# Graph attention and a mixture of experts on one core: the scores of graphs 2 and 3 spread by transfers instead of pick products, with a new order of steps on four engines

### Which function is being tuned?

```python
x = x + tanh(g_xattn[0]) * xattn(ctx_512, layernorm(x), ...)        # two graph attention layers
xt = layernorm(x)
logits = tanh(xt @ Wg1.T) @ Wg2.T                                    # [1024, 8]
top_logits, top_idx = top_k(logits, 2)
scores = zeros_like(logits).at[rows, top_idx].set(softmax(top_logits))
h    = silu(einsum('td,ehd->teh', xt, Wup) + bup)                    # 8 experts, 128 hidden
down = einsum('teh,eoh->teo', h, Wdown) + bdown
x = x + tanh(g_ffn[0]) * einsum('te,teo->to', scores, down)
```

### Which lines change?

It has four parts.

1. **Graphs 2 and 3 have no pick products.** GpSimd copies their scores once more, as plain float32, into columns 64 to 71 of `score_parts`. After the transposes, ScalarE copies partitions 64 to 71 of the bank to `score_rows` (8 x 256). SyncE stores that to a scratch tensor in HBM (8 KB), waits for it to land, and loads it back with one row of 2048 numbers for all 128 partitions (`score_bc`, 1 MB). `dve_weigh` reads the scores from `score_bc` for steps 16 to 31. Picks remain for steps 0 to 15.
2. **The hits are found on VectorE.** After a graph's logits, two more instructions make `pool_same` (2 x 8 comparisons for each token); GpSimd multiplies and adds, 5 chained instructions where there were 9.
3. **Copies and banks.** The copy to `score_t` goes from VectorE to ScalarE. The gate product goes into bank `XT` instead of `ROUTE`, and the check's products into bank 3.
4. **New slots** for the steps of graphs 1 to 3, in tables by slot. The turned scores of graphs 0 to 3 were in slots 7, 14, 22 and 30, and are now in 6, 14, 20 and 26. Transposes were in 6, 12, 20; they are in 5, 13, 19. Gate products were in 8, 16, 24; they are in 8, 15, 21. The last `dve_finish` but one stays in slot 36, and the check's flag moves from slot 38 to 39.

```diff
-SCORE_PLACE = (7, 6, 6, 6)
-NORM_PLACE = (3, 2, 2, None)
+NORM_AT = {2: ((1, 0),), 3: ((1, 1),), 11: ((2, 0), (2, 1)), 16: ((3, 0),), 17: ((3, 1),)}
+XT_AT = {5: 1, 13: 2, 19: 3}
+GATE_AT = {8: 1, 15: 2, 21: 3}
+LOGITS_AT = {10: 1, 16: 2, 22: 3}
+DIFF_AT = {1: 0, 11: 1, 17: 2, 23: 3}
+SCORE_AT = {6: 0, 14: 1, 20: 2, 26: 3}
...
+            def score_out(run, b):
+                k = b - FIRST_SPREAD
+                sp.wait_ge(score_rows_rdy, run * (B - FIRST_SPREAD) + k + 1)
+                sp.dma_start(score_hbm[b][:].rearrange("a (e n) -> (a e) n", e=E),
+                             score_rows[ROW_AT:ROW_AT + E, k, :]).then_inc(score_st[b], 16)
+                sp.wait_ge(score_st[b], 16 * (run + 1))
+                sp.dma_start(score_bc[:, k, :, :].rearrange("p e n -> p (e n)"),
+                             score_hbm[b][:].broadcast_to([P, E * N])).then_inc(score_bc_ld[b], 16)
+
+            score_out(0, 2)
+            score_out(0, 3)
...
-            pool.wait_ge(lidx_rdy, C * (nb + 1))
-            link(nc.gpsimd.tensor_copy(lidx_f[:, r, 0:2], lidx[:, r, 0:2]))
-
             pool.wait_ge(lth_rdy, nb + 1)
...
-            for k in range(2):
-                for t in range(C * b, C * b + C):
-                    link(nc.gpsimd.tensor_scalar(hit[:, k, t, :], expert_no[:], lidx_f[:, t, k:k + 1], prob[:, k, t:t + 1],
-                                                 ALU.is_equal, ALU.mult), k == 1 and t == C * b + C - 1)
...
+            pool.wait_ge(same_rdy, run * (B - 1) + b)
+            link(nc.gpsimd.tensor_tensor(pool_hit[:], pool_same[:, r, :, :],
+                                         pool_prob[:].rearrange("p t (k a) -> p t k a", a=1).broadcast_to([P, C, 2, E]), ALU.mult))
+            link(nc.gpsimd.tensor_tensor(score[:, r, :], pool_hit[:, :, 0, :], pool_hit[:, :, 1, :], ALU.add))
...
+        def act_scores(act, run, b):
+            act.wait_ge(score_mm, run * B + b + 1)
+            if b >= FIRST_SPREAD:
+                nc.scalar.copy(score_rows[ROW_AT:ROW_AT + E, b - FIRST_SPREAD, :],
+                               bank[ROW_AT:ROW_AT + E, ROUTE, 0:N]).then_inc(score_rows_rdy, 1)
+            nc.scalar.copy(score_t[:, b, :], bank[:, ROUTE, 0:N]).then_inc(score_t_rdy, 1)
...
-                if PICK_LAG <= i < STEPS + PICK_LAG:
+                if PICK_LAG <= i < PICKED + PICK_LAG:
                     pe_pick(pe, run, i - PICK_LAG)
...
             dve.wait_ge(silu_rdy, n + 1)
-            dve.wait_ge(pick_mm, n + 1)
+            if b < FIRST_SPREAD:
+                dve.wait_ge(pick_mm, run * PICKED + k + 1)
+            elif e == 0:
+                dve.wait_ge(score_bc_ld[b], 16 * (run + 1))
+            weight = bank[:, PICK[n % 2], 0:N] if b < FIRST_SPREAD else score_bc[:, b - FIRST_SPREAD, e, :]
...
-            nc.vector.tensor_tensor(hid[:, n % 2, :], act_out(n), bank[:, PICK[n % 2], 0:N],
-                                    ALU.mult).then_inc(hid_rdy, 1)
+            nc.vector.tensor_tensor(hid[:, n % 2, :], act_out(n), weight, ALU.mult).then_inc(hid_rdy, 1)
```

More of the change, by code:

```diff
@@ L161, in build @@
         score_t = sb("score_t", [P, B, N], F32R)
+        score_rows = sb("score_rows", [P, B - FIRST_SPREAD, N])
+        score_bc = sb("score_bc", [P, B - FIRST_SPREAD, E, N])
+        score_hbm = {b: nc.dram_tensor(f"score_hbm{b}", [1, E * N], F32) for b in range(FIRST_SPREAD, B)}
         act_sb = sb("act_sb", [P, SILU_SLOTS, N])
@@ L233, in build @@
                              "score_step", "first_step", "score_rdy", "score_mm", "score_t_rdy"))
+        score_rows_rdy, lidx_f_rdy, same_rdy = sem("score_rows_rdy"), sem("lidx_f_rdy"), sem("same_rdy")
+        score_st, score_bc_ld = ({b: sem(f"{n}{b}") for b in range(FIRST_SPREAD, B)} for n in ("score_st", "score_bc_ld"))
         up_mm, pick_mm, silu_rdy, hid_rdy, hid_hi_rdy, hid_lo_rdy, down_mm, first_half_mm, out_rdy, stored = (
@@ L262, in act_out, with score_marks @@
             return act_sb[:, n % SILU_SLOTS, :]
+        def score_marks(run, b):
+            return 2 * (run * B + b + 1) + run * (B - FIRST_SPREAD) + max(0, b + 1 - FIRST_SPREAD)
         def down_sums(b, t):
-            return bank[:, UP[0], 0:D] if (b, t) == (B - 1, 1) else bank[:, DOWN[b % 2], t * D:(t + 1) * D]
+            return bank[:, XT, 0:D] if (b, t) == (B - 1, 1) else bank[:, DOWN[b % 2], t * D:(t + 1) * D]
         def turned_bank():
@@ L348, in general @@
                     sp.dma_start(ctxt_b, ctx_t[:, bass.ds(b * N, N)]).then_inc(g_graph_ld, 16)
+                for b in range(FIRST_SPREAD, B):
+                    score_out(1, b)
                 store(1)
@@ L535, in act_xt, with act_norm @@
             nc.scalar.copy(xt_hi[:, b, :, :], both(XT)).then_inc(xt_hi_rdy, 1)
-        def act_norm(act, run, b):
+        def act_norm(act, run, b, t):
             act.wait_ge(shift_rdy, run * B + b + 1)
-            for t in range(C):
-                nc.scalar.activation(xn[:, C * b + t, :], xa[:, C * b + t, :], ACT.Identity, bias=shift[:, C * b + t:C * b + t + 1],
-                                     scale=rstd[:, C * b + t:C * b + t + 1]).then_inc(xn2_rdy, 1)
+            nc.scalar.activation(xn[:, C * b + t, :], xa[:, C * b + t, :], ACT.Identity, bias=shift[:, C * b + t:C * b + t + 1],
+                                 scale=rstd[:, C * b + t:C * b + t + 1]).then_inc(xn2_rdy, 1)
         def act_gate(act, run, b):
@@ L568, in act_experts @@
             for i in range(STEPS + PICK_LAG):
-                b, e = i // E, i % E
                 if i < STEPS:
                     act_silu(act, run, i)
[L572 to L575, removed]
+                if i in TANH_AT:
+                    act_gate(act, run, TANH_AT[i])
+                if i in DIFF_AT:
+                    act_diff(act, run, DIFF_AT[i])
                 if i >= PICK_LAG:
                     act_hid(act, run, i - PICK_LAG)
[L578 to L581, removed]
+                for b, t in NORM_AT.get(i, ()):
+                    act_norm(act, run, b, t)
+                if i in XT_AT:
+                    act_xt(act, run, XT_AT[i])
+                if i in SCORE_AT:
+                    act_scores(act, run, SCORE_AT[i])
                 for step in extra.get(i, ()):
@@ L714, in pe_gate @@
                 pe.wait_ge(wg1_lo_rdy, 1)
-            else:
-                pe.wait_ge(score_t_rdy, nb)
             pe.wait_ge(xt_lo_rdy, nb + 1)
             for t in range(C):
-                dst = bank[:, ROUTE, t * 2 * E:(t + 1) * 2 * E]
+                dst = bank[:, XT, t * 2 * E:(t + 1) * 2 * E]
                 for c in range(C):
@@ L726, in pe_score @@
         def pe_score(pe, run, b):
-            pe.wait_ge(score_rdy, 2 * (run * B + b + 1))
+            nb = run * B + b
+            pe.wait_ge(score_rdy, score_marks(run, b))
+            if nb >= 1:
+                pe.wait_ge(score_t_rdy, nb)
             for t in range(C):
@@ L744, in pe_good_count @@
             pe.wait_ge(good_rdy, 1)
-            pe.wait_ge(score_t_rdy, B)
-            nc.tensor.matmul(bank[:, ROUTE, CHECK_COL:CHECK_COL + NT], ones[:], good[:],
+            nc.tensor.matmul(bank[:, CHECK, CHECK_COL:CHECK_COL + NT], ones[:], good[:],
                              start=True, stop=True).then_inc(good_mm, 1)
@@ L822, in pe_experts @@
         def pe_experts(pe, run, extra):
-            for i in range(STEPS + DOWN_LAG):
-                b, e = i // E, i % E
+            for i in range(SLOTS):
                 if i < STEPS:
                     pe_up(pe, run, i)
-                if PICK_LAG <= i < STEPS + PICK_LAG:
+                if PICK_LAG <= i < PICKED + PICK_LAG:
                     pe_pick(pe, run, i - PICK_LAG)
```

109 lines of the change are left out of this document (59 added, 50 removed).

### What did one profiled run look like?

How to read it: one execution, slowest core, us unless ns; L and a number is a source line. 1 busy time by engine, 2 the same in 40 slices (tenths; PEclk the granted TensorE clock), 3 DMA queues, 4 the chain that set the end, 5 groups by cost and what they waited for, 6 DMA issues and landing times.

```text
span 88.0 us, 1904 instructions
## 1 busy us (share of the span) xinstructions
PE 79.7 (91%) x587; PEld 75.1 (85%) x587; DVE 66.2 (75%) x214; ACT 52.3 (59%) x125; POOL 42.2 (48%) x95
## 2 busy tenths in 40 slices
PE   4999999999998959999799999999999999999800
PEld 4988868978997939999699999999999999999600
DVE  4876998965799297999978599784368857898510
ACT  1429999765868642676975696878455545433100
POOL 7980858779766740429910019400876977000000
PEclk9999999999999999999999999999999999999999
DMA  1999728950380440000000000300000030003022
GB/s 35 271 277 385 320 19 335 417 194 7 119 252 26 119 117 2 0 0 11 4 0 0 0 7 0 123 0 0 0 7 0 16 103 0 0 0 119 4 81 64
DMA packets 4890, 7.56 MB, mean 86 GB/s; under 512 B 1258, under 2 KB 4044, under 8 KB 4492
## 3 DMA queue, kind: packets, MB, share of 16 engines
q1 hardware_dynamic: 4252, 5.54, 19.1%
q0 software_dynamic: 464, 1.59, 5.3%
q10 hardware_dynamic: 160, 0.26, 1.2%
HBM read 5.80 MB, written 1.59 MB: 84 GB/s over the span
## 4 chain that ended last, share of the span: by engine, by line
PE 59%; DVE 19%; issue 6%; ACT 5%; POOL 5%; DVEq 1%; POOLq 0%
PE bank L769 7%; PE bank L770 6%; PE bank L774 6%; PE bank L814 5%; PE bank L898 5%; PE bank L816 5%; PE bank L815 5%; DVE hid_lo L1118 5%; PE bank L919 4%; PE bank L925 3%; PE bank L789 3%; PE bank L887 2%; DVE h L1189 2%; POOL hit L383 2%; PE bank L722 2%
## 5 line engine op out<-in xcount | busy, mean ns | idle before, releaser
L556 ACT ACTIVATE act_sb<-bank,small_sb 128x256 f32<-128x256 f32 x32 | 14.9, 472 | 10.1 <-PE bank L774 9.6
L1110 DVE TENSOR_TENSOR hid<-act_sb,bank 128x256 f32<-128x256 f32 x32 | 13.4, 419 | 8.8 <-PE bank L789 7.3
L564 ACT CAST hid_hi<-hid 128x256 fp32r<-128x256 f32 x32 | 13.0, 407 | 10.9 <-DVE hid L1110 10.0
L814 PE MATMUL bank<-wdown_hi,hid_hi 128*128 128x256 f32 x64 | 18.4, 288 | 0.3 <-ACT hid_hi L564 0.3
L769 PE MATMUL bank<-xt_hi,wup_hi 128*128 128x256 f32 x64 | 17.8, 300 | 0.4 <-ACT act_sb L556 0.4
L816 PE MATMUL bank<-wdown_hi,hid_lo 128*128 128x256 f32 x64 | 18.1, 283 | 0.0
L815 PE MATMUL bank<-wdown_lo,hid_hi 128*128 128x256 f32 x64 | 18.0, 280 | 0.0
L770 PE MATMUL bank<-xt_hi,wup_lo 128*128 128x256 f32 x64 | 16.6, 281 | 0.0
L1118 DVE TENSOR_TENSOR hid_lo<-hid,hid_hi 128x256 fp32r<-128x256 f32 x32 | 13.4, 420 | 0.2
L774 PE MATMUL bank<-xt_lo,wup_hi 128*128 128x256 f32 x64 | 12.8, 281 | 0.0
L769 PEld LDWEIGHTS bank<-xt_hi,wup_hi 128*128 128x128 f32 x64 | 12.1, 188 | 0.7 <-ACT act_sb L556 0.6
(11 more groups left out here) (150 smaller groups left out, 170.1 us busy)
## 6 DMA issues: line engine op xcount, KB each, us to landing
x_sb<-in_x SPq DMA_DIRECT2D x4, 256.0 KB, 4.4
wup_sb<-in_wup SPq DMA_DIRECT2D x1, 1024.0 KB, 6.3
wdown_sb<-in_wdown SPq DMA_DIRECT2D x1, 1024.0 KB, 5.0
wdown_hi<-in_wdown POOLq DMA_DIRECT2D x1, 1024.0 KB, 6.1
out<-out_sb SPq DMA_DIRECT2D x3, 256.0 KB, 2.1
z_hbm<-elu_exp SPq DMA_DIRECT2D x2, 256.0 KB, 3.0
check_sb<-in_check_w SPq DMA_DIRECT2D x1, 320.0 KB
w_sb<-in_w SPq DMA_DIRECT2D x1, 256.0 KB, 4.7
```

The source lines that it names most:

```text
L556: nc.scalar.activation(act_out(n), bank[:, up_bank(n), 0:N], ACT.Silu, bias=bup_sb[:, k % E:k % E + 1]).then_inc(silu_rdy, 1)
L564: nc.scalar.copy(hid_hi[:, n % HID_SLOTS, :], hid[:, n % 2, :]).then_inc(hid_hi_rdy, 1)
L814: nc.tensor.matmul(dst, hid_hi[:, n % HID_SLOTS, part], wdown_hi[:, e, :], start=False, stop=False, skip_group_check=True)
L1110: nc.vector.tensor_tensor(hid[:, n % 2, :], act_out(n), bank[:, PICK[n % 2], 0:N], ALU.mult).then_inc(hid_rdy, 1)
```

### What were the times without the change?

| | us |
|---|---|
| median of 3 runs (lowest, highest) | 91.03 (90.33, 91.17) |
| the profiled execution | 89.88 |
| its span | 88.0 |

### What was predicted before the run?

TensorE was taken to bound the kernel to 73.3 us, VectorE from there. Step 24 coming 4.57 earlier, plus 0.13 after it, less 0.3, made 4.4: profiled 85.5, median 86.6 us, range 85.0 to 89.5.

### Faster or slower?

Run time went down by 4.2%.

The changed kernel takes 86.88 us (median of 4 runs, 86.53 to 87.42); the kernel before took 90.75 beside it (4 runs, 90.33 to 91.17). The ratio is 0.958, with a 95% interval from 0.950 to 0.966. The profiled execution took 86.63 us, of which the span is 84.8; before it was 89.88 and 88.0.

A forecast was written before the change was run, and what follows sets the result against it.

The forecast's parts named there:

- Slots 5 to 15: TensorE's early slots: waits go, slot 9 starts at 32.35 (was 34.17), slot 15 at 41.06 (was 43.60).
- charge of 0.3: Loss of 0.3 us allowed for tight places in slots 9 to 14: VectorE's load, TensorE's waits for down and silu.
- Picks: Sixteen go; eight in slots 24 to 31 save TensorE 0.94 us, eight in slots 32 to 39 give nothing.
- VectorE keeps the early lead: Rival, chance 0.18 for some or all: 2.5 us won by slot 15 return as TensorE waits; 89.1, or 87.9 with half.
- The round trip: Scores of graphs 2 and 3 through HBM: copy 0.41, store 1.9, hops 0.2, load 4.5, 7.0 us in all.
- Here nothing else moves: Assumption behind taking 4.5 us for the 1 MB score load: no other transfer shares with it.
- over 6 us: Sign that the prediction is wrong: the load of scores takes over 6 us.
- The fast load: Good end of the forecast: load 3.8, step 24 at 68.5, TensorE ends at 77.3; 85.7 us. Forecast with it: 0.62.
- The tail: From step 24's weigh (69.2 for 73.77) to the last down: 8.7 us for 8.83, 0.13 gained; VectorE sets the end.
- Sum: Whole kernel: 4.57 + 0.13 - 0.3 = 4.4 us gained; profiled execution 85.5, median 86.6.
- The broadcast load is slow: Rival, chance 0.14: one row read 128 times makes the score load slow; at 6.3 90.2 us, at 8.0 93.6.

The follow-up runs named there:

- e5: The change, but graph 0's scores copied to score_t on VectorE again, at the end of slot 7: 88.08 us, 0.966 of the kernel before.
- e4: The change, but hits found on GpSimd again, with the cast of the indices: 87.84 us, 0.970 of the kernel before.
- e2: The change, but all 32 picks kept, no transfer of scores, check's products in ROUTE two slots later: 88.46 us, 0.976 of the kernel before.
- e1: The change, but SyncE issues the output stores of graphs 0 and 1 only after graph 3's scores land: 86.26 us, again 86.53; 0.950 and 0.955 of before.
- e6: e1 with graph 3's scores loaded in two transfers of 512 KB: 86.19 us, 0.953 of the kernel before.
- e7: e1 with ScalarE doing hid_hi ahead of the slot's silu from slot 29 on: 85.43 us, 0.944 of the kernel before.
- e8: e7 with the load in two halves and six places for hid_hi and hid_lo instead of four: 86.04 us, 0.951 of the kernel before.
- e3: The change, but graph 3's scores turned in slot 30 instead of slot 26: 93.17 us, 1.033 of the kernel before.
- e0: The change itself, run again as the yardstick for later runs: 86.74 us, 0.954 of the kernel before.

### Why was the prediction right, point by point?

- **Slots 5 to 15.** The steps came out one by one: 27.78 for 27.75, 32.32 for 32.35, 41.21 for 41.06 plus a charge of 0.3. From slot 9 to slot 15 it took 8.89 for 8.71. The terms that the prediction names for this stretch add up to 8.4 only: the turning of graph 1's scores (0.2) is not among them. The waits that were to go went. e5 and e4 put each back: 1.0 us for the copy with its restart, 0.7 for GpSimd's list in slot 14. GpSimd's graph 1 took 2.5 us for 2.3.
- **Picks.** Slots without one take 1.41 us (66.94 to 68.35), and step 31 was through TensorE at 69.76 for 69.85. In e2 the seven picks ahead of the last up cost 0.74, 0.106 each for 0.12.
- **VectorE keeps the early lead** (rival): did not happen; TensorE lists no wait between slot 5 and step 28's down.
- **The round trip, the term that was mis-sized.** "Here nothing else moves" was wrong for graph 3. The prediction had SyncE's stores of graphs 0 and 1 queue "behind the score trips", and did not ask what they do to a load that is issued but not landed: 4.5 was right for graph 2 (4.6) and for graph 3 with the stores held back (4.5), but it was 6.0 in the change, the very edge of "over 6 us", from which on the prediction would have called itself wrong. From its issue to the weigh it is 6.10, 1.6 more than the sum had. Half of it was made up by luck: from the start of the copy to the load's issue (62.60 to 64.27) it took 1.67, where copy, store and hops had 2.5. ScalarE's copy stood at 62.60 for 62.2, since VectorE reached step 16 on its own at 59.63 for 59.2. So step 24 was weighed at 70.37 for 69.2, which is 0.4 and 1.6 less 0.8. The Trainium skill ("DMA: Bandwidth & Descriptors", "Anatomy of one DMA") tells of GpSimd's own path; by its figures, an estimate, the small store would take about 2.0 and the load 4.4. Here, from SyncE's queue, the store was shorter (1.33 and 1.28), and the undisturbed load agreed (4.3 to 4.8).
- **The fast load**, the good end (the last down at 77.3 instead of 77.9, before the charge), had the wrong bound. It let VectorE start graph 3 whenever the load lands. e1 and e6 show that below 4.5 nothing is won, for ScalarE's hid_hi stands behind silus at TensorE's pace (in e6 the first half landed after 3.9, and nothing moved); e7 and e8 give 0.5 and 0.9 us once that order and the four places are changed.
- **The tail.** From the weigh of step 24 to the last down 8.54 for 8.7: 6.82 to the last weigh for 6.8, and then 1.72 for 1.9, so the flag cost nothing between the last two hid_lo. Behind it, 0.5 us more than before lay between the last down and the end of the span (5.9 for 5.4), not foreseen; VectorE's last finish starts 0.62 for 0.55 behind the last down, and the rest lies behind that finish. All ten traces of the experiments have 5.5 to 6.4 there too, so it may belong to the new end of the program; it was not taken apart.
- **Sum.** The last down moved by 3.7 us, where the terms and the charge made 4.4; with the 0.5 behind it the profiled execution gained 3.25 and took 86.63, 1.1 more than the 85.5 of the sum. The median is only 0.3 above the forecast of 86.6, since the forecast added the 1.15 that lay between profiled execution and median before, and for the changed kernel this is 0.25. So the median flatters the sum by 0.9 us, and this part of the agreement is luck.
- **The broadcast load is slow** (rival): it did not come as told, for one row read 128 times cost nothing that shows (4.6 for graph 2); one load of the two was slow, for another reason. e3 shows how steep that side is. The 1.29 us of waiting at step 24 are what was left of a margin; turned four slots later, the same change loses 3% to the kernel before.

### What carries over to other kernels?

When a transfer is on the path, list what the same queue issues between its issue and its landing, not only what stands ahead of it, and hold unneeded stores back by one wait (here the load went from 6.0 to 4.5 us, though only 0.4 to 0.6 of it reached the end). When a term gets faster, ask which engine's own order holds the next one: here a wait for data turned into a wait behind unrelated work in ScalarE's list, then into a wait for a place. When a wait is put down to work that was done long before, look at what else the engine waits for: in e5 it was a transfer. Take effects of under 1 us from distances between marks within the traces, where they repeat to 0.25 us or better, when the times of whole runs spread by 1 to 2.

### What did the runs show of the hardware?

- A load of 1 MB that reads one row of 8 KB for all 128 partitions takes 4.3 to 4.8 us alone; plain loads of that size took 5.0 and 6.3 beside others. With two stores of 256 KB issued from 0.4 us behind it on, it takes 5.8 to 6.1 (6.0 in the change; e0, e3, e4 and e5 have it too), and the stores' median goes from 2.1 to 6.3.
- Halving it did not halve its time: in e8 the first half of 512 KB, issued at 63.96, was used at 67.94, 4.0 us later, against 4.5 for the whole in e7. In e6 and in e8 the first half landed after 3.9, the second after 4.7 and 4.8.
- A store of 8 KB, with the wait for it, took 1.27 to 1.34 us from its issue to that of the load behind it in 19 of 20 cases, and 2.37 in one (e5); another store of that size in the kernel before had 1.9 to its landing.
- In e3 TensorE stood from about 72 to 77.6. Its granted clock was 1.00 up to 75, 0.80 in the window from 75 to 76 and 0.50 (1.2 GHz) from 76 to 82. At that level windows of 1 us have 6 or 7 products, after it 11.
- Four comparisons on GpSimd took 2.50 us in e4 where the same kind took 1.80 before. Why was not tried.
